# Normalized input kept as two fp16 parts, with half of each normalization on GpSimd

## What was changed

The transposed normalized input is no longer stored as float32. ScalarE copies it from PSUM as float32 for the feed-forward layer and again as fp16; VectorE subtracts the fp16 part from PSUM and stores the remainder as fp16. The two parts fill the space of the float32 array. Values, queries and keys are sums of three fp16 products (high by high, high by remainder, remainder by high), with the weights split likewise. On TensorE the value products move behind the transposes of the next sequence. The scale of the exponential goes into the query and key weights by a square root, so `Exp` has no scale operand. GpSimd normalizes the second 128 rows of each sequence; VectorE keeps the first.

```diff
-        xnT_all = sb("xnT_all", [128, B, T])
+        x_store = sb("x_store", [128, B * T])
+        xnT_parts = x_store[:, :].bitcast(f16).rearrange("p (b i t) -> p b i t", b=B, i=2)
...
+        def stored(b, o, i):
+            return xnT_parts[:, bass.ds(b + o, 1), i, :].rearrange("p o t -> p (o t)")
...
# GpSimd, step1
+                b = s - 1
...
+                    nc.gpsimd.tensor_scalar(xn[:, c, 1, :], x_in[:, c, 1, :], mv[:, c, 1, 0:1], rstd[:, c, 1:2],
+                                            ALU.subtract, ALU.mult).then_inc(xn_rest, 1)
...
# ScalarE, step1
-                b = s - 3
+                b = s - 2
...
-                    act.wait_ge(xT_ok, b + o + 1)
-                    nc.scalar.copy(xnT_all[:, bass.ds(b + o, 1), :].rearrange("p o t -> p (o t)"), xT[:, b % 2, :]).then_inc(xT_kept, 1)
+                    if b >= 2:
+                        act.wait_ge(h_ps, b + o - 1)
+                    act.wait_ge(xT_ps, b + o + 1)
+                    nc.scalar.copy(xT[:, b % 2, :], bank[(0, 6)[b % 2]][:, 0:T]).then_inc(xT_ok, 1)
+                    nc.scalar.copy(stored(b, o, 0), bank[(0, 6)[b % 2]][:, 0:T]).then_inc(xT_hi_ok, 1)
...
# ScalarE, step2
-                    nc.scalar.activation(probs[:, t, :], bank[4 + t % 2][:, :], ACT.Exp, scale=s_unit[:, 0, t // 3:t // 3 + 1]).then_inc(exp_ok, 1)
+                    nc.scalar.activation(probs[:, t, :], bank[4 + t % 2][:, :], ACT.Exp).then_inc(exp_ok, 1)
...
# VectorE, step1
-                    nc.vector.tensor_copy(xT[:, b % 2, :], bank[(0, 6)[b % 2]][:, 0:T]).then_inc(xT_ok, 1)
+                    dve.wait_ge(xT_hi_ok, b + o + 1)
+                    nc.vector.tensor_tensor(stored(b, o, 1), bank[(0, 6)[b % 2]][:, 0:T], stored(b, o, 0), ALU.subtract).then_inc(xT_lo_ok, 1)
...
-                    for j in range(TB):
-                        last = nc.vector.tensor_scalar(xn[:, c, j, :], x_in[:, c, j, :], mv[:, c, j, 0:1], rstd[:, c, j:j + 1],
-                                                       ALU.subtract, ALU.mult)
-                    last.then_inc(xn_ok, 1)
+                    nc.vector.tensor_scalar(xn[:, c, 0, :], x_in[:, c, 0, :], mv[:, c, 0, 0:1], rstd[:, c, 0:1],
+                                            ALU.subtract, ALU.mult).then_inc(xn_ok, 1)
...
# VectorE, preparation at the tenth step, before the first stage's loop
+                nc.vector.tensor_copy(A_parts[:, 0, :], A[:, :])
+                nc.vector.tensor_copy(wkd_parts[:, 0, :], wkd[:, :]).then_inc(parts_step, 1)
+                dve.wait_ge(parts_step, 1)
+                nc.vector.tensor_tensor(A_parts[:, 1, :], A[:, :], A_parts[:, 0, :], ALU.subtract)
+                nc.vector.tensor_tensor(wkd_parts[:, 1, :], wkd[:, :], wkd_parts[:, 0, :], ALU.subtract).then_inc(parts_step, 1)
...
# TensorE, step1, now behind the transposes
+                b = s - 3
...
+                    for j in range(TB):
+                        at = bank[(1, 7)[b % 2]][:, G * L * j:G * L * (j + 1)]
+                        hi, lo = (stored(b, o, i)[:, 128 * j:128 * j + 128] for i in range(2))
+                        mm(at, hi, wvd_parts[:, 0, :], start=True, stop=False)
+                        mm(at, hi, wvd_parts[:, 1, :], start=False, stop=False)
+                        last = mm(at, lo, wvd_parts[:, 0, :], start=False, stop=True)
...
# TensorE, step2
-                    mm(k_bank(b, looped)[0:G * L, 0:T], wkd[:, :], xnT(b), start=True, stop=True).then_inc(k_ps, 1)
+                    products(k_bank(b, looped)[0:G * L, 0:T], wkd_parts, slice(0, G * L), b).then_inc(k_ps, 1)
...
+                def products(at, weights, columns, b):
+                    mm(at, weights[:, 0, columns], stored(b, o, 0), start=True, stop=False)
+                    mm(at, weights[:, 0, columns], stored(b, o, 1), start=False, stop=False)
+                    return mm(at, weights[:, 1, columns], stored(b, o, 0), start=False, stop=True)
...
-                        last = mm(bank[0][:, T * g:T * g + T], A[:, 128 * g:128 * g + 128], xnT(b), start=True, stop=True)
+                        last = products(bank[0][:, T * g:T * g + T], A_parts, slice(128 * g, 128 * g + 128), b)
```

More of the change, by code:

```diff
@@ L38, in layernorm_mla_attention_times_routed_ffn_gate @@
     MASKED = -1e30
-    M_UNIT = 16.0
+    M_UNIT = 4096.0
     TINY = 1e-20
@@ L64, in layernorm_mla_attention_times_routed_ffn_gate @@
         wkd = sb("wkd", [128, G * L])
-        wvd = sb("wvd", [128, G * L])
+        A_parts = sb("A_parts", [128, 2, H * L], f16)
+        wkd_parts = sb("wkd_parts", [128, 2, G * L], f16)
+        wvd_parts = sb("wvd_parts", [128, 2, G * L], f16)
         U = sb("U", [128, G, D])
@@ L101, in layernorm_mla_attention_times_routed_ffn_gate @@
         b2o_row = flat[0:E, 4224:4224 + D]
-        flat2 = xnT_all[:, :, :].rearrange("p b t -> p (b t)")
+        flat2 = x_store[:, :]
         W2_sb = flat2[:, 0:2048].rearrange("p (e f h) -> p e f h", e=E, f=FB)
@@ L180, in layernorm_mla_attention_times_routed_ffn_gate @@
         x1_ld = [sem(f"x1_ld{c}") for c in range(CYC)]
-        eps_add, rstd_ok, xn_ok = sem("eps_add"), sem("rstd_ok"), sem("xn_ok")
-        xT_ps, xT_ok, xT_kept, xb_ok = sem("xT_ps"), sem("xT_ok"), sem("xT_kept"), sem("xb_ok")
+        eps_add, rstd_ok, xn_ok, xn_rest = sem("eps_add"), sem("rstd_ok"), sem("xn_ok"), sem("xn_rest")
+        xT_ps, xT_ok, xT_hi_ok, xT_lo_ok, xb_ok = sem("xT_ps"), sem("xT_ok"), sem("xT_hi_ok"), sem("xT_lo_ok"), sem("xb_ok")
         wsel_ld = [sem(f"wsel_ld{c}") for c in range(CYC)]
@@ L193, in layernorm_mla_attention_times_routed_ffn_gate @@
         s_ps, max_ok, mT_ps, m_row_ok = (sem(n) for n in ("s_ps", "max_ok", "mT_ps", "m_row_ok"))
-        kq_dve, kq_pe = sem("kq_dve"), sem("kq_pe")
+        kq_dve, kq_pe, kq_pool, parts_step = sem("kq_dve"), sem("kq_pe"), sem("kq_pool"), sem("parts_step")
         st_ps, exp_ok, causal_ok = sem("st_ps"), sem("exp_ok"), sem("causal_ok")
@@ L233, in layernorm_mla_attention_times_routed_ffn_gate @@
         LAGS2, FIRST2 = 9, 10
-        KQ_STEPS = 13
         KQ_READ = {4: 1, 6: 4, 8: 8}
@@ L306, in step1 @@
                         sp.wait_ge(xn_ok, b + o - CYC + 1)
+                        sp.wait_ge(xn_rest, b + o - CYC + 1)
                     load_x(b, o, x1_ld, c)
@@ L383, in step2 @@
                         sp.wait_ge(xn_ok, B)
+                        sp.wait_ge(xn_rest, B)
                     sp.dma_start(x_in[:, c:c + 2, :, :], x_v[bass.ds(b + o, 2), :, :, :].rearrange("e p j d -> p e j d")).then_inc(x2_ld[c // 2], 16)
@@ L435, in step1 @@
                     nc.gpsimd.tensor_tensor(rstd[:, c, :], var_eps[:, b % 2, :], neg_half[:, :], ALU.pow).then_inc(rstd_ok, 1)
+                b = s - 1
+                if live(b, looped):
+                    c = b % CYC
+                    made = count(pool, b + o + 1, looped)
+                    read = count(pool, b + o - CYC + 1, looped) if b >= CYC else 0
+                    pool.wait_ge(pool_const, 2)
+                    pool.wait_ge(rstd_ok, made)
+                    if b >= CYC:
+                        pool.wait_ge(xb_ok, read)
+                        pool.wait_ge(xT_ps, read)
+                    nc.gpsimd.tensor_scalar(xn[:, c, 1, :], x_in[:, c, 1, :], mv[:, c, 1, 0:1], rstd[:, c, 1:2],
+                                            ALU.subtract, ALU.mult).then_inc(xn_rest, 1)
                 b = s - 4
@@ L439, in step1 @@
                     pool.wait_ge(xn_ok, b + o + 1)
+                    pool.wait_ge(xn_rest, b + o + 1)
                     pool.wait_ge(wsel_ld[c], 16 * (uses(b, w, CYC) + 1))
@@ L445, in step1 @@
                     last.then_inc(xb_ok, 1)
-            run(pool, step1, LAGS1, FIRST1, left=LEFT)
+            for s in range(FIRST1):
+                step1(s, 0, 0, False)
+                if s == 8:
+                    pool.wait_ge(kq_dve, 9)
+                    nc.gpsimd.tensor_tensor(a_unit[:, 1:2], a_unit[:, 0:1], neg_half[0:G, 0:1], ALU.pow).then_inc(kq_pool, 1)
+            run(pool, step1, LAGS1, FIRST1, begun=FIRST1, left=LEFT)
             def step2(s, o, w, looped):
@@ L540, in exponent @@
                         act.wait_ge(gate_ok, B)
-                        act.wait_ge(kq_dve, KQ_STEPS)
                     if b >= 1:
@@ L717, in _ @@
             dve.wait_ge(wvd_ps, 1)
-            nc.vector.tensor_copy(wvd[:, :], bank[7][:, 256:256 + G * L]).then_inc(wvd_ok, 1)
+            nc.vector.tensor_copy(wvd_parts[:, 0, :], bank[7][:, 256:256 + G * L]).then_inc(wv_step, 1)
+            dve.wait_ge(wv_step, 5)
+            nc.vector.tensor_tensor(wvd_parts[:, 1, :], bank[7][:, 256:256 + G * L], wvd_parts[:, 0, :], ALU.subtract).then_inc(wvd_ok, 1)
             dve.wait_ge(U_ps, 1)
@@ L757, in query_units, with unit_roots @@
                 nc.vector.tensor_scalar(a_unit[:, 0:1], a_unit[:, 0:1], TINY, None, ALU.max).then_inc(kq_dve, 1)
-                dve.wait_ge(kq_dve, 9)
```

(42 more changed lines are left out.)

## What the kernel has to compute

```python
xn = _layernorm(x, axis=-1)
q = (xn @ wq).reshape(Bq, Tq, 2, 4, 128)
k = einsum('bkhl,ld->bkhd', (xn @ wk_down).reshape(Bq, Tq, 2, 32), wk_up)
v = einsum('bkhl,ld->bkhd', (xn @ wv_down).reshape(Bq, Tq, 2, 32), wv_up)
probs = softmax(causal(einsum('bqhrd,bkhd->bhrqk', q, k) * 128 ** -0.5))
s = einsum('bhrqk,bkhd->bqhrd', probs, v).reshape(Bq, Tq, 1024) @ wo
h = gelu(einsum('bsh,bhf->bsf', xn, W1[sel]) + b1[sel])
g = silu(xn + 0.3 * ((einsum('bsf,bfh->bsh', h, W2[sel]) + b2[sel]) @ Wo + bo))
out = x + s * g
```

## Baseline

| what | value |
|---|---|
| median of three runs | 449.32 us |
| profiled execution, its own time | 454.49 us |
| span in the trace | 452.7 us |
| TensorE products busy | 410.8 us, 91% |
| VectorE busy | 346.3 us, 76% |
| ScalarE busy | 333.5 us, 74% |
| GpSimd busy | 284.4 us, 63% |

### Its profile

One profiled execution on the slowest core, in us unless ns is written; L12 is line 12 of the kernel. 1 busy time (PEld: TensorE's weight loads), 2 busy tenths in 40 slices (PEclk: granted clock), 3 DMA queues, 4 the chain that ended last, 5 costly groups with the idle time before them and its releaser, 6 DMA issues.

```text
span 452.7 us, 14840 instructions
## 1 busy us (share of the span) xinstructions
PE 410.8 (91%) x4645; PEld 322.0 (71%) x4676; DVE 346.3 (76%) x853; ACT 333.5 (74%) x686; POOL 284.4 (63%) x363
## 2 busy tenths in 40 slices
PE   3788899999988899999999999999999999978884
PEld 2677788888854567777777777777777777766663
DVE  4064998888766688887888788888888788866773
ACT  2223466666651999889998999899998999887791
POOL 4023466666600668886788778886888778876622
PEclk9996999999996999999999999999999999998889
DMA  4704444444322231343332422424234333343011
GB/s 141 207 12 154 152 152 174 164 171 163 118 68 77 66 96 55 84 109 84 93 94 71 118 86 70 107 71 113 76 78 106 88 90 86 79 101 99 4 48 48
DMA packets 49400, 45.01 MB, mean 99 GB/s; under 512 B 5923, under 2 KB 38484, under 8 KB 49364
## 3 DMA queue, kind: packets, MB, share of 16 engines
q1 hardware_dynamic: 49364, 44.55, 34.3%
HBM read 11.80 MB, written 4.19 MB: 35 GB/s over the span
## 4 chain that ended last, share of the span: by engine, by line
PE 44%; DVE 18%; issue 16%; ACT 8%; DMA 4%; SPq 3%; POOL 3%; DVEq 1%; POOLq 1%; ACTq 0%
DVE neg_max L797 7%; PE bank L1053 6%; PE bank L1080 5%; PE bank L1008 4%; PE bank L1106 3%; PE bank L1105 3%; PE bank L1104 3%; ACT big L545 3%; ACT big L554 3%; PE bank L1084 3%; PE bank L1055 2%; DVE xn L811 2%; PE bank L1019 2%; PE bank L1081 2%; PE bank L876 2%
## 5 line engine op out<-in xcount | busy, mean ns | idle before, releaser
L466 POOL TENSOR_TENSOR big<-big 128x512 f16<-128x512 f32 x120 | 160.6, 1348 | 56.3 <-ACT big L554 53.1
L545 ACT ACTIVATE big<-bank,s_unit 128x512 f32<-128x512 f32 x192 | 130.9, 685 | 25.1 <-PE bank L1081 19.2
L797 DVE TENSOR_REDUCE neg_max<-bank 128x2 f32<-128x512 f32 (+1 forms) x192 | 130.1, 681 | 15.1 <-PE bank L1055 12.2
L554 ACT CAST big<-big 128x512 f16<-128x512 f32 x192 | 116.8, 612 | 6.3 <-POOL big L455 2.9
L1053 PE MATMUL bank<-k_stack,q_stack 96*128 96x128 f16 (+1 forms) x512 | 75.6, 251 | 10.7 <-DVE neg_max L797 5.4
L790 DVE TENSOR_TENSOR big<-big 128x512 f16<-128x512 f32 x72 | 71.0, 994 | 0.3 <-ACT big L554 0.2
L1104 PEld LDWEIGHTS bank<-v_w,big 128*128 128x128 f16 x768 | 61.0, 96 | 11.2 <-issue 2.3
L1104 PE MATMUL bank<-v_w,big 128*128 128x33 f16 x768 | 65.4, 178 | 2.7 <-DVE big L790 2.6
L1106 PE MATMUL bank<-v_w,big 128*128 128x33 f16 x768 | 65.3, 178 | 0.0
L1105 PE MATMUL bank<-v_w,big 128*128 128x32 f16 x768 | 65.3, 178 | 0.0
L455 POOL TENSOR_SCALAR_AFFINE_SELECT big<-big 128x512 f32<-128x512 f32 x64 | 41.7, 651 | 35.5 <-ACT big L545 33.3
(11 more groups left out here) (151 smaller groups left out, 793.6 us busy)
## 6 DMA issues: line engine op xcount, KB each, us to landing
big<-big SPq DMA_DIRECT2D x32, 321.0 KB, 2.5
q_stack<-q_hi SPq DMA_DIRECT2D x64, 128.0 KB, 2.6
x_in<-L_attn_x SPq DMA_DIRECT2D x32, 128.0 KB, 2.2
q_stack<-q_lo SPq DMA_DIRECT2D x64, 64.0 KB, 2.2
x_in<-L_attn_x SPq DMA_DIRECT2D x16, 256.0 KB, 3.1
out<-zth SPq DMA_DIRECT2D x16, 256.0 KB, 3.1
v_w<-v_all SPq DMA_DIRECT2D x16, 132.0 KB, 2.1
k_stack<-k_parts SPq DMA_DIRECT2D x30, 64.0 KB, 2.1
```

Source lines behind the costliest of these rows:

```text
L466: nc.gpsimd.tensor_tensor(p_lo[:, b % 2, t, :], probs[:, t, :], p_hi[:, b % 2, t, :], ALU.subtract).then_inc(lo_rest, 1)
L545: nc.scalar.activation(probs[:, t, :], bank[4 + t % 2][:, :], ACT.Exp, scale=s_unit[:, 0, t // 3:t // 3 + 1]).then_inc(exp_ok, 1)
L554: nc.scalar.copy(p_hi[:, b % 2, t, :], probs[:, t, :]).then_inc(p_hi_ok, 1)
L797: nc.vector.tensor_reduce(neg_max[:, b % 2, blk, R * g + heads.start:R * g + heads.stop], bank[2 + u % 2][:, :].rearrange("p (h k) -> p h ...
```

## Expected

TensorE was taken to pace the attention stage, TensorE and VectorE to bind the first. The sum was 449.3 - 5 (attention) - 3 (first stage) + 0.5, or about 441.5 us, between 432 and 450.

## Measured

Slower: a run takes 5.9% more time than it did.

The changed kernel takes 476.16 us (median of four runs, 474.46 to 477.74) beside 449.66 us (median of four, 447.0 to 451.36): ratio 1.059, 95% interval 1.052 to 1.067, slower. The profiled execution took 474.64 us.

What follows compares the result with a forecast made beforehand.

Steps and rivals of the forecast that it cites:

- the bound of the first stage: First stage: TensorE (19.52 of 20 us) and VectorE (17.09) both bind.
- the room for one more piece: First stage: GpSimd, busy 12.81 of 20 us, can take a piece like its 0.44 us additions.
- the forecast's bound of about 2.7 us a sequence: First stage: 132 TensorE instructions at 18 a sequence make a period of about 2.7 us.
- The term of the queries and keys: Attention stage: fp16 products save 0.32 us of TensorE time a sequence, at most 9 us over 29 sequences.
- The gain of 5 us in the attention stage: Attention stage: 5 us expected of at most 9, with ScalarE 91% busy and scores waiting on VectorE's maxima.
- the exponentials stay six a sequence: Attention stage: ScalarE's exponentials keep their number, six a sequence; no saving is counted for them.
- The strongest way to the other side: First stage: ScalarE's copies, then VectorE's remainder, add 0.3 us a sequence, making 459 us; slower by over 1% 0.13.
- the 3 us that the forecast had counted for the first stage: First stage: a gain of 0.1 us a sequence, 3 us over 32.

## Afterwards

### Why the prediction was wrong

The forecast was 441.5 us (the terms of its sum make 441.8), 8 us faster; the time was 476.16 us, 26.5 us slower.

**The main cause: GpSimd's normalization lies in a loop that already set the first stage's pace.** The forecast took TensorE and VectorE for the bound of the first stage, because they were busy 19.52 and 17.09 of 20 us, and held that GpSimd, at 12.81, had the room for one more piece. This is the step that failed. GpSimd's idle time was not room: it waited there for VectorE's aggregated statistics, 19.2 us in 22 waits between 60 and 120 us of the kernel before, and VectorE aggregated only behind a gate sum that waited for GpSimd's last additions. This loop turned in the sum of its parts, whatever the busy shares: 2.74 us a sequence on the mean before, 3.54 after, with 0.81 us of normalization inside. The whole first stage grew from 85.4 to 105.2 us. With the normalization alone moved to GpSimd, in the kernel that was otherwise the old one, the time rose by 20.2 us to 471.92 us. With it put back on VectorE in the changed kernel, the first stage fell from 105.2 to 86.1 us. And with GpSimd keeping the work but VectorE aggregating ahead of the gate sum, which opens the loop, the first stage fell to 86.6 us. It fell no further; TensorE was then busy 19.87 of 20 us, so the forecast's bound of about 2.7 us a sequence was there too, and the loop's lay right beside it. The piece was also mis-sized: it was priced like GpSimd's additions of 0.44 us and took 0.81. The larger figure alone would still have fitted into the idle time that the forecast counted on.

On this the Trainium skill, GPSIMD Engine Reference, section 4.1 Engine selection, calls GpSimd about twice slower than VectorE for elementwise work with two inputs and roughly at line rate with one. The trace does not agree for this instruction, which has one tensor input and two per-partition operands: it took 805 ns on GpSimd and 351 ns on VectorE, and longer than GpSimd's own two-input addition of the same size, 439 ns.

**The term of the queries and keys was right in size.** The forecast counted 0.32 us less TensorE time a sequence. The keys fell from 0.58 to 0.45 us in the chain of waits and the queries from 0.87 to 0.65 us, 0.35 us together. TensorE's share of the stage fell from 39.03 to 37.02 of 40 us, though part of that is the longer steps.

**The gain of 5 us in the attention stage turned into a loss of 7.8 us.** The forecast treated the stage as TensorE's with ScalarE next, and left out what a new rhythm does to VectorE and GpSimd. VectorE and GpSimd both subtract the fp16 part of the probabilities from them, and two of these remainders, one on each engine, begin within some tenths of a us of each other; the one that begins second waits for the other. In the kernel before VectorE's began first in each of the first 25 steps. In the changed kernel it began behind GpSimd's in about every second sequence and took up to 1.68 us in place of 0.68, on the way from the maxima to the scores: steps of about 10.04 and 8.94 us in turn, 9.53 on the mean of the first 25, against 9.22 before. With that remainder moved behind the third maxima, and nothing else, the mean fell to 8.87 us and the kernel to 457.32 us. This is 0.35 us a sequence less than before the change, but it is not the worth of the fp16 products by themselves: in that order VectorE's other remainder is short too, about 0.84 us where it took 1.31 before the change, and the old kernel was not run with it. So what the attention stage would have gained without the collision is not shown.

On this the Trainium skill, SBUF — State Buffer, section Who interferes with whom, says that a VectorE instruction with two SBUF inputs contends with a GpSimd instruction that reads SBUF, calls the ports that they share an exclusive lock, and says that the order of issue decides which one is blocked. The trace agrees: VectorE took 0.68 us and GpSimd 1.66 where VectorE began 0.04 us ahead, and 1.67 and 1.16 us where it began 0.04 us behind.

**A part of the change was overlooked.** The forecast said that the exponentials stay six a sequence and gave their shape no price. Without a per-partition scale each takes 595 ns in place of 685, 0.54 us of ScalarE a sequence. It shifted the rhythm as the rest of the change did: with the exponentials alone shortened, or with all of the change but that, one step in four was long; with both, about one in two.

On this the Trainium skill, ScalarE: Activation LUTs, section What ACT_TABLE_LOAD costs, gives about 93 ns for each per-partition operand of an activation. The trace agrees: 90 ns.

**The strongest way to the other side was named wrongly.** It was to be ScalarE's two copies ahead of the values. With the whole fp16 route kept and only the normalization back on VectorE, the first stage took 86.1 us against 85.4 before: the route cost next to nothing. Nor did it gain the 3 us that the forecast had counted for the first stage; the loop turned in 2.74 us as before, and TensorE was busy 19.95 of 20 us.

What stays open is why VectorE comes second in every second sequence with the whole change and in every fourth with a part of it. Putting the normalization back and moving the remainder were not tried together; if what each saved adds up, 19.1 us in the first stage and 18.0 in the second, an estimate is 439 us.

### What to carry to other kernels

Before work is given to an engine with idle time, read what ends that idle time: if it waits for an engine that in turn waits for it, and that loop sets the pace, the new work adds its full length to each turn, however low the busy share is. Such a loop is opened by order as well as by less work: here one instruction moved ahead of a wait was worth as much as taking the new work away. And where VectorE and GpSimd both read SBUF, a saving elsewhere can change which of two overlapping instructions begins first, so the one that others wait for should stand away from GpSimd's long ones.

### What the runs showed of the hardware that was not expected

GpSimd's normalization of a 128x128 tile took 805 ns, 2.3 times VectorE's 351 ns and 1.8 times its own two-input addition of 439 ns. The same VectorE subtraction of 128x512 took 0.68 us or up to 1.68 us, by whether GpSimd's subtraction had begun; 0.04 us decided it. An exponential of 128x512 took 595 ns with a constant scale and 685 ns with a scale operand, even one of ones.
